# Attention start in a new order, Q from three f32r products, value products four steps behind

## The chip, the cores and the metric
The kernel runs on one core of a Trainium2 chip. The metric is the device time of one execution in microseconds (us). TensorE (PE) multiplies and writes to PSUM, VectorE (DVE), ScalarE (ACT) and GpSimd (POOL) work on tiles, SyncE (SP) issues DMAs. Each engine runs its own instructions in the order in which they are written and waits on semaphores.

## What is computed
A gated cross-attention layer, followed by a mixture of experts (8 experts, 2 per token, and one shared), both with a residual. x is 8 x 512 x 256, the context 8 x 1024 x 192, 8 heads of 64, all f32:

```python
def attention(x, context):
    q = (x @ Wq).reshape(B, Nq, HEADS, DIM_HEAD)
    k = (context @ Wk).reshape(B, context.shape[1], HEADS, DIM_HEAD)
    v = (context @ Wv).reshape(B, context.shape[1], HEADS, DIM_HEAD)
    sim = jnp.einsum('bihd,bjhd->bhij', q, k) * SCALE
    attn = jax.nn.softmax(sim, axis=-1)
    out = jnp.einsum('bhij,bjhd->bihd', attn, v)
    return out.reshape(B, Nq, HEADS * DIM_HEAD) @ Wo + bo

x = x + jnp.tanh(g_xattn[0]) * attention(_layernorm(x), ctx_768)
x = x + jnp.tanh(g_ffn[0]) * moe(_layernorm(x))
```

## The kernel before
The eight batch entries are called elements. An element has four windows, one for each pair of heads, and a window has 16 steps, t = 0 to 15: eight key chunks of 128 for each of its two heads. All engines walk the same list of windows and steps, each with its own function `element`, and constants such as `T_Q`, `T_K`, `T_MB` or `T_DEN` say at which step a side job stands. The order is thus written by hand, and semaphores hold it together.

Most products are made of f32r parts: an operand is cast to f32r (`_hi`), the rest is a second f32r operand (the low part), and a product has three terms: hi x hi, hi x low, low x hi. K and V take five f32r matmuls for their two chunks of the context's 192 rows. Q alone is a plain f32 product over two chunks of x.

In a step TensorE does the following, as far as the step has it: the score product of this step (`score_step`, two matmuls); the value product of a step `LAG` = 3 steps earlier (`pv_step`, three matmuls), which waits for `p_lo`; a row-maximum product for the next head (`max_scores`, two matmuls into `psMS`), every second step; a side job. ScalarE computes exp twice out of the same PSUM bank, to f32 (`probs`) and to f32r (`p_hi`); GpSimd subtracts them to `p_lo` (`low_part`). `probs` has NB = 3 buffers, `p_lo` and `p_hi` have NP = 4. VectorE reduces the row maxima (`row_max`), and after four of them TensorE turns them into a row (`max_to_row`), which VectorE puts into Q's second part (`max_row`); the score products of that head wait for it. The side jobs are Q and K of the next pair (t = 0, 1, 2), the V products of the next element (last window from t = 11, five of them; the other three at t = 0 to 2 of its first window), the transposes of the next x (third window, t = 3 and 5, copied out by VectorE's `xt_out`) and the output products of the element before (first window, t = 12 to 15). Side jobs share two PSUM banks, `psW`, by the table `bank_of`; `job` waits until the bank's last reader is done.

The softmax sums come out of the value products. Behind the last of a pair VectorE copies them (`sums_out`, into `denp`), SP spreads them with DMAs (`spread_sums`), VectorE inverts them (`sums`, `rdens`, at t = `T_DEN`: 6 in the first window for the last pair of the element before, 8 in others), two more DMAs bring them back to `denp`, and GpSimd multiplies (`norm_pair`, t = 10 or 11). The output products wait for that.

Ahead of the first element stand the loads, the layer norm of x, its transposes, Q, K, six row-maximum products, and then five V products; ScalarE and PE wait for all weights at once (`w_in`, eight loads). GpSimd fills all second parts of Q and K with zeros before the first layer norm. After the last element follow the shared expert, the routing tables and the expert tiles.

Of the kernel before, what the change touches and what calls it, by code (L numbers as in the profile page):

```python
# [19 lines left out]
F32 = mybir.dt.float32  # L20
# [7 lines left out]
P = 128  # L28
# [16 lines left out]
LAG = 3  # L45
NP = 4
# [23 lines left out]
def flamingo_layer(nc, x, ctxT, g_xattn, g_ffn, Wq, Wk, Wv, Wo, bo, gate_wT, w1T, b1, w2T, b2, ws1T, bs1, ws2T,  # L70
                   bs2, out):
    ctx = ExitStack()
    with ctx:
# [16 lines left out]
        tgbs2 = sb("tgbs2", [P, D])  # L90
# [4 lines left out]
        count_i = sb("count_i", [P, TILES], I32)  # L95
# [4 lines left out]
        ids_i = sb("ids_i", [P, BATCH, TT, 2], I32)  # L100
        pads_i = sb("pads_i", [P, 3, P], I32)
        pads = sb("pads", [P, ROWS])
        zero_rows = sb("zero_rows", [P, D])
# [19 lines left out]
        esc = sb("esc", [P, TT, E])  # L123
# [38 lines left out]
        wq = sb_a("wq", [P, DCH, INNER])  # L162
        xnT = sb_a("xnT", [P, DCH, NQ])
        xn = sb_a("xn", [P, TT, D])
        ctx_raw = xn[:].rearrange("p t d -> p (t d)")
        ctx_first = [xb[i][:].rearrange("p t d -> p (t d)") for i in (1, 2)]
# [12 lines left out]
        p_lo = sb_a("p_lo", [P, NP, NQ], F32R)  # L179
        p_hi = sb_a("p_hi", [P, NP, NQ], F32R)  # L180
        oT = sb_a("oT", [P, PAIRS, NQ])
# [14 lines left out]
        b2r = sb("b2r", [P, E, D])  # L196
        hT = sb("hT", [P, FC, NQ])
# [37 lines left out]
        psF1 = bank[0:2]  # L235
        psH, psHT, psY, psX = bank[0], bank[1], bank[2], bank[3]


        w_in, late_in, small_in = sem("w_in"), sem("late_in"), sem("small_in")
        ctx_hi_ok, ctx_lo_ok, w_hi_ok, w_lo_ok = sem("ctx_hi_ok"), sem("ctx_lo_ok"), sem("w_hi_ok"), sem("w_lo_ok")  # L240
# [7 lines left out]
        q_twice, k_twice = sem("q_twice"), sem("k_twice")  # L248
        v_full, v_sb, xt_full, xt_sb = sem("v_full"), sem("v_sb"), sem("xt_full"), sem("xt_sb")
# [35 lines left out]
        N_W, N_SMALL = 8, 6  # L285
# [5 lines left out]
        def _(sp):  # L291
            def load_ctx(b):

                need(sp, xt_full, b * DCH + DCH)
                sp.dma_start(ctx_raw, ctxT[b, 0:P, :]).then_inc(ctx_in, 16)
# [10 lines left out]
            sp.dma_start(w_raw[2], Wv[0:P, :]).then_inc(w_in, 16)  # L306
            for i in range(2):
                sp.dma_start(w_raw[3][REST * i:REST * i + REST, :], Wv[P:DC, :]).then_inc(w_in, 16)
            sp.dma_start(wo[:], Wo.rearrange("(c p) n -> p c n", p=P)).then_inc(w_in, 16)
# [35 lines left out]
            sp.wait_ge(ids_const, 4)  # L345
# [109 lines left out]
        def _(pool):  # L455
# [88 lines left out]
            for b in range(BATCH):  # L544
                element(b, b == 0, b == BATCH - 1)
# [1085 lines left out]
```

## Time and profile before
| what | value |
|---|---|
| runs, median (lowest to highest) | 1529.54 us (1528.89 to 1532.67) |
| the profiled execution: time, span | 1531.84 us, 1529.8 us |
| busy: TensorE, VectorE, ScalarE, GpSimd | 95%, 58%, 57%, 64% of the span |
| mean granted TensorE clock | 0.987 |

The span is that of the program's instructions; the time of the execution contains 2 us around it. A TensorE product is pipelined, so a row's duration overlaps the next; what a product holds the engine for is read from start to start. In a row the idle time ahead of an instruction stands in square brackets, with what ended it.

### The profile page before, as it was taken

Reading aid. Unit: us, or ns where it says so; the run is one execution under the profiler, and the core shown is the slowest. Engines: PE = TensorE matmul, PEld = TensorE weight load, DVE = VectorE, ACT = ScalarE, POOL = GpSimd, SP = SyncE. Lnnn points to the kernel's source line nnn. Section 1 sums busy time; section 2 is a strip of 40 time slices with the busy share of each in tenths; the row PEclk is TensorE's granted clock in tenths of the full one; section 3 lists DMA queues with packets and bytes.
Section 4 is the critical chain, followed back from the end, with each engine's and each line's share of the span. In section 5 each row is a group of like instructions: output and inputs, shape, how many; then the busy total and the mean of one; then the engine's idle time right before and its main releaser. Section 6 shows DMA issues by size and latency. Waiting matters only on the chain. (4 is left out here: it accounts for less than half of the span.)

```text
span 1529.8 us, 21143 instructions
## 1 busy us (share of the span) xinstructions
PE 1460.2 (95%) x6137; PEld 1087.3 (71%) x6137; DVE 882.9 (58%) x1415; ACT 874.7 (57%) x1626; POOL 986.3 (64%) x861
## 2 busy tenths in 40 slices
PE   3899999999999999999999999999779999999998
PEld 1677777777777777777777777777555767767655
DVE  5567666866776776677677768665332222222245
ACT  2488778768767866876787787687212222222221
POOL 3287578778858867886885887689425666444300
PEclk8799999999999999999999999999999999999999
DMA  5112113112312211221131121117742122212181
GB/s 137 28 28 68 36 43 102 45 29 56 90 31 60 84 49 29 84 77 29 42 97 36 43 74 45 29 37 240 196 125 63 63 66 66 66 63 66 42 308 66
DMA packets 56444, 112.35 MB, mean 73 GB/s; under 512 B 19844, under 2 KB 25476, under 8 KB 56080
## 3 DMA queue, kind: packets, MB, share of 16 engines
q1 hardware_dynamic: 39088, 79.20, 18.1%
q0 software_dynamic: 8992, 18.96, 3.9%
q10 hardware_dynamic: 8256, 12.86, 2.6%
q8 instruction: 55, 0.90, 0.3%
q14 instruction: 53, 0.43, 0.1%
HBM read 60.60 MB, written 25.08 MB: 56 GB/s over the span
## 5 line engine op out<-in xcount | busy, mean ns | idle before, releaser
L496 POOL TENSOR_TENSOR p_lo<-probs,p_hi 128x512 fp32r<-128x512 f32 x512 | 665.6, 1316 | 259.3 <-ACT p_hi L656 257.2
L972 DVE TENSOR_REDUCE mcol<-psMS 128x1 fp32r<-128x1024 f32 x256 | 313.3, 1224 | 152.8 <-PE psMS L1325 150.0
L654 ACT ACTIVATE probs<-bank 128x512 f32<-128x512 f32 x512 | 307.4, 600 | 143.6 <-PE bank L1353 131.8
L656 ACT ACTIVATE p_hi<-bank 128x512 fp32r<-128x512 f32 x512 | 305.1, 596 | 0.0
L1352 PE MATMUL bank<-q,k 128*128 128x512 f32 x512 | 224.4, 438 | 0.6
L1366 PE MATMUL bank<-p_hi,v_hi 128*128 128x512 f32 x512 | 204.7, 400 | 5.8 <-POOL p_lo L496 5.7
L1353 PE MATMUL bank<-q,k 128*128 128x512 f32 x512 | 202.2, 395 | 0.0
L1368 PE MATMUL bank<-p_lo,v_hi 128*128 128x512 f32 x512 | 201.5, 394 | 0.0
L1367 PE MATMUL bank<-p_hi,v_lo 128*128 128x512 f32 x512 | 200.5, 392 | 0.0
L1325 PE MATMUL psMS<-k,q 128*128 128x512 f32 x512 | 163.2, 400 | 7.9 <-DVE mcol L972 5.6
L571 POOL DMA_INDIRECT y_dram<-ys,id_i x72 | 70.6, 980 | 115.5 <-DVE ys L1218 113.1
L1528 PE MATMUL bank<-w,xsT 128*128 x288 | 137.2, 599 | 2.6 <-DVE hid L1210 2.0
L1210 DVE TENSOR_TENSOR hid<-bank,b1r 128x512 f32<-128x512 f32 x72 | 49.8, 691 | 152.7 <-PE bank L1537 144.3
L1545 PE MATMUL bank<-w,hidT 128*128 x576 | 136.4, 380 | 1.1 <-ACT hidT L791 0.8
L1352 PEld LDWEIGHTS bank<-q,k 128*128 128x128 f32 x512 | 96.5, 188 | 38.3 <-DVE q L978 8.2
L1366 PEld LDWEIGHTS bank<-p_hi,v_hi 128*128 128x128 f32 x512 | 96.0, 188 | 37.8 <-POOL p_lo L496 17.2
L1325 PEld LDWEIGHTS psMS<-k,q 128*128 128x128 f32 x512 | 96.7, 190 | 33.1 <-issue 11.5
L791 ACT ACTIVATE hidT<-bank 128x512 f32<-128x512 f32 x72 | 43.0, 597 | 134.1 <-PE bank L1545 134.1
L1353 PEld LDWEIGHTS bank<-q,k 128*128 128x128 f32 x512 | 96.6, 189 | 24.3 <-issue 7.4
L1545 PEld LDWEIGHTS bank<-w,hidT 128*128 128x128 f32 x576 | 103.8, 190 | 12.9 <-issue 1.7
L1368 PEld LDWEIGHTS bank<-p_lo,v_hi 128*128 128x128 f32 x512 | 96.0, 188 | 22.5
L1367 PEld LDWEIGHTS bank<-p_hi,v_lo 128*128 128x128 f32 x512 | 96.2, 188 | 21.5
(186 smaller groups left out, 2151.7 us busy)
## 6 DMA issues: line engine op xcount, KB each, us to landing
k<-k SPq DMA_DIRECT2D x64, 256.0 KB, 3.7
q<-q SPq DMA_DIRECT2D x64, 128.0 KB, 2.3
denp<-rden_dram SPq DMA_DIRECT2D x64, 128.0 KB, 2.9
w<-y_dram SPq DMA_DIRECT2D x16, 512.0 KB, 10.4
xb<-in_x SPq DMA_DIRECT2D x8, 512.0 KB, 4.3
xn_dram<-xn SPq DMA_DIRECT2D x8, 512.0 KB, 5.0
xn2T_dram<-xn2T SPq DMA_DIRECT2D x8, 512.0 KB, 3.3
sT<-xn2T_dram SPq DMA_DIRECT2D x8, 512.0 KB, 7.6
```

Of the source, the lines that this page charges most:

```text
L496: nc.gpsimd.tensor_tensor(p_lo[:, n % NP, :], probs[:, n % NB, :], p_hi[:, n % NP, :].bitcast(F32), ALU.subtract).then_inc(p_lo_ok, 1)
L654: nc.scalar.activation(probs[:, n % NB, :], psS[n % 2], ACT.Exp, scale=SCALE).then_inc(exp_done, 1)
L656: nc.scalar.activation(p_hi[:, n % NP, :], psS[n % 2], ACT.Exp, scale=SCALE).then_inc(p_hi_ok, 1)
L972: nc.vector.reduce_max(mcol[:, h % 2, t:t + 1], psMS[:], AX.X).then_inc(mx_done, 1)
L1325: last = nc.tensor.matmul(psM[half], q2[p % 2][e][:, 0, t * P:t * P + P], k2[p % 2][e][:, 0, KEYS * half:KEYS * half + KEYS], start=True, ...
L1352: nc.tensor.matmul(psS[n % 2], k[:, 0, cols], q[:, 0, :], start=True, stop=False)
L1353: nc.tensor.matmul(psS[n % 2], k[:, 1, cols], q[:, 1, :], start=False, stop=True).then_inc(s_full, 1)
L1366: nc.tensor.matmul(psO[h % 2][:], hi, p_hi[:, n % NP, :], start=(c == 0), stop=False)
L1367: nc.tensor.matmul(psO[h % 2][:], lo, p_hi[:, n % NP, :], start=False, stop=False)
L1368: nc.tensor.matmul(psO[h % 2][:], hi, p_lo[:, n % NP, :], start=False, stop=(c == CC - 1)).then_inc(pv_done, 1)
L1528: last = nc.tensor.matmul(psH[:], xsT[:, c, :], w1[:, bass.ds(e, 1), c * FF:c * FF + FF].rearrange("p a f -> p (a f)"), start=(c == 0), st ...
L1545: last = nc.tensor.matmul(psY[:, 0:D], hidT[:, f, :], w2[:, bass.ds(e, 1), f * D:f * D + D].rearrange("p a d -> p (a d)"), start=(f == 0), ...
```

## The change
- Q: Wq and the transposed x get hi and low parts (`wq_hi`, `wq`, `xnT_hi`, `xnT`). `q_product` has six f32r matmuls in place of two f32 ones. `xt_out` casts and then subtracts. In the start ScalarE does the casts, and GpSimd subtracts Wq and Wv.
- `LAG` 3 to 4, `p_hi` with five buffers, `p_lo` with four (NL). The V products of the next element are four in its last window ahead (t = 12 to 15) and four in its first; `T_O7` and `T_DEN` of the first window move by one step, and `bank_of` gives the fourth V product the other bank.
- The start: separate semaphores for Wk, Wq, Wv and Wo; K products stand ahead of Q, which goes to a bank of `psMS`; row-maximum products and V products alternate, four V and five maxima ahead of the first element; GpSimd fills half of the second parts ahead of the layer norm and the rest later. The small loads move from ScalarE's queue to SP's.
- Some constants lie in the place of other tiles; `tgbs2` is loaded and scaled after the attention; `logits` takes the place of `esc`.

```diff
-LAG = 3
-NP = 4
+LAG = 4
+NP = 5
+NL = 4
...
+        def q_bank(b, p):
+            return psM[0] if b == 0 and p == 0 else psW[bank_of("q", p, 0)][:]
...
@@ GpSimd
+            pool.wait_ge(wq_hi_ok, 1)
+            nc.gpsimd.tensor_tensor(wq[:], wq_raw, wq_hi[:].bitcast(F32), ALU.subtract).then_inc(wq_lo_ok, 1)
+            for i in range(2):
+                pool.wait_ge(w_hi_ok, i + 3)
+                nc.gpsimd.tensor_tensor((wv0, wv1)[i][:], w_raw[2 + i], (wv0_hi, wv1_hi)[i][:].bitcast(F32), ALU.subtract
+                                        ).then_inc(wv_lo_ok, 1)
+            second_parts(1)
...
-                need(pool, pv_done, n - NP + 1)
+                need(pool, pv_done, n - NL + 1)
...
@@ ScalarE, the start
-            act.wait_ge(w_in, 16 * N_W)
+            act.wait_ge(wk_in, 16 * 3)
             nc.scalar.copy(wk0_hi[:], w_raw[0]).then_inc(w_hi_ok, 1)
             nc.scalar.copy(wk1_hi[:], w_raw[1]).then_inc(w_hi_ok, 1)
             ctx_high(0, 1)
-            act.wait_ge(init, 14)
-            q_out(0, 0)
-            for half in range(KH):
-                k_out(0, 0, half)
+            act.wait_ge(wq_in, 16)
+            nc.scalar.copy(wq_hi[:], wq_raw).then_inc(wq_hi_ok, 1)
+            for c in range(DCH):
+                act.wait_ge(xt_full, c + 1)
+                nc.scalar.copy(xnT_hi[:, c, :], psW[bank_of("xt", 0, c)][:]).then_inc(xt_hi_ok, 1)
+            act.wait_ge(wv_in, 16 * 3)
             nc.scalar.copy(wv0_hi[:], w_raw[2]).then_inc(w_hi_ok, 1)
             nc.scalar.copy(wv1_hi[:], w_raw[3]).then_inc(w_hi_ok, 1)
+            act.wait_ge(init, 7)
+            k_out(0, 0, 0)
+            q_out(0, 0)
+            k_out(0, 0, 1)
...
@@ VectorE
             def xt_out(b, c):
                 dve.wait_ge(xt_full, b * DCH + c + 1)
-                nc.vector.tensor_copy(xnT[:, c, :], psW[bank_of("xt", 0, c)][:]).then_inc(xt_sb, 1)
+                need(dve, q_full, b * PAIRS)
+                nc.vector.tensor_copy(xnT_hi[:, c, :], psW[bank_of("xt", 0, c)][:]).then_inc(xt_hi_ok, 1)
+                dve.wait_ge(xt_hi_ok, b * DCH + c + 1)
+                nc.vector.tensor_tensor(xnT[:, c, :], psW[bank_of("xt", 0, c)][:], xnT_hi[:, c, :].bitcast(F32), ALU.subtract
+                                        ).then_inc(xt_sb, 1)
...
@@ TensorE
                 for c in range(DCH):
-                    last = nc.tensor.matmul(ps[:], wq[:, c, p * P:p * P + P], xnT[:, c, :], start=(c == 0),
-                                            stop=(c == DCH - 1))
+                    nc.tensor.matmul(ps, wq_hi[:, c, heads], xnT_hi[:, c, :], start=(c == 0), stop=False)
+                    nc.tensor.matmul(ps, wq_hi[:, c, heads], xnT[:, c, :], start=False, stop=False)
+                    last = nc.tensor.matmul(ps, wq[:, c, heads], xnT_hi[:, c, :], start=False, stop=(c == DCH - 1))
                 last.then_inc(q_full, 1)
...
-            pe.wait_ge(w_in, 16 * N_W)
-            q_product(0, 0)
             pe.wait_ge(w_lo_ok, 2)
             for half in range(KH):
                 k_product(0, 0, half)
-            pe.wait_ge(init, 14)
-            for j in range(TT * KH):
-                max_scores(0, 0, j)
+            pe.wait_ge(wq_lo_ok, 1)
+            q_product(0, 0)
+            pe.wait_ge(init, 7)
+            pe.wait_ge(q_lo_ok, 2)
+            pe.wait_ge(wv_lo_ok, 2)
+            pe.wait_ge(v_init, 2)
+            for t in range(TT - 1):
+                max_scores(0, 0, KH * t)
+                v_product(0, t)
+            max_scores(0, 0, KH * (TT - 1))
             max_to_row(0, 0)
-            for j in range(TT * KH, WIN - T_MS):
-                max_scores(0, 0, j)
-            pe.wait_ge(w_lo_ok, 4)
-            pe.wait_ge(v_init, 2)
-            for c in range(CC - LAG):
+            max_scores(0, 0, KH * TT)
+            for c in range(TT - 1, CC - LAG):
                 v_product(0, c)
...
-T_O, T_O7, T_O0, T_SUM, T_DEN, T_NORM, T_OUT, T_RES = 4, 3, 16, 5, (6, 8), (10, 11), (12, 13, 14, 15), 14
+T_O, T_O7, T_O0, T_SUM, T_DEN, T_NORM, T_OUT, T_RES = 4, 4, 16, 5, (7, 8), (10, 11), (12, 13, 14, 15), 14
...
     if kind == "v":
-        return (0, 1, 0, 0, 1, 0, 0, 0)[which]
+        return (0, 1, 0, 1, 0, 0, 0, 0)[which]
```

VectorE in the first window of the fourth element, from the second half of K (`k_10`, `k_11`) to the inverse of the sums, before:

```order
L951 TENSOR_TENSOR k_11<-bank,k_11 64x512 [waits k_sb]
L972 TENSOR_REDUCE mcol<-psMS 128x1 [waits ms_full]
L988 COPY denp<-bank 64x512 [waits o_norm,pv_done]
L917 TENSOR_TENSOR pos<-bank,run 128x32 [waits run_ok,r_full]
L919 TENSOR_TENSOR run<-run,bank 128x8 [waits r_read]
L972 TENSOR_REDUCE mcol<-psMS 128x1 [waits ms_full,m_full]
L978 TENSOR_TENSOR q_01<-bank,ident 4x512 [waits m_full]
L995 RECIPROCAL rdens<-dens 128x8 [waits rdens_out,dens_in]
L972 TENSOR_REDUCE mcol<-psMS 128x1 [waits ms_full]
```

and there now:

```order
L984 TENSOR_TENSOR k_11<-bank,k_11 64x512 [waits k_sb]
L1009 TENSOR_REDUCE mcol<-psMS 128x1 [waits ms_full]
L989 TENSOR_TENSOR v_lo<-bank,v_hi 128x4x2x64 [waits v_sb]
L1025 COPY denp<-bank 64x512 [waits o_norm,pv_done]
L950 TENSOR_TENSOR pos<-bank,run 128x32 [waits run_ok,r_full]
L952 TENSOR_TENSOR run<-run,bank 128x8 [waits r_read]
L1009 TENSOR_REDUCE mcol<-psMS 128x1 [waits ms_full,m_full]
L1015 TENSOR_TENSOR q_01<-bank,ident 4x512 [waits m_full]
L1009 TENSOR_REDUCE mcol<-psMS 128x1 [waits ms_full]
L1032 RECIPROCAL rdens<-dens 128x8 [waits rdens_out,dens_in]
```

The low part of the fourth V product now stands ahead of `sums_out` (`denp`), and the inverse stands behind one more row maximum.

VectorE in the third window, around the second half of the transposed x, before:

```order
L972 TENSOR_REDUCE mcol<-psMS 128x1 [waits ms_full,m_full]
L988 COPY denp<-bank 64x512 [waits o_norm,pv_done]
L962 COPY xnT<-bank 128x512 [waits xt_full]
L978 TENSOR_TENSOR q_01<-bank,ident 4x512 [waits m_full]
L972 TENSOR_REDUCE mcol<-psMS 128x1 [waits ms_full]
```

and there now:

```order
L1009 TENSOR_REDUCE mcol<-psMS 128x1 [waits ms_full,m_full]
L1025 COPY denp<-bank 64x512 [waits o_norm,pv_done]
L996 CAST xnT_hi<-bank 128x512 [waits q_full,xt_full]
L998 TENSOR_TENSOR xnT<-bank,xnT_hi 128x512 [waits xt_hi_ok]
L1015 TENSOR_TENSOR q_01<-bank,ident 4x512 [waits m_full]
L1009 TENSOR_REDUCE mcol<-psMS 128x1 [waits ms_full]
```

One more instruction stands ahead of `max_row` (`q_01`), for which the next head's scores wait.

TensorE in the start, from the first row-maximum product on (`psMS`), before:

```order
L1325 MATMUL psMS<-k_00,q_00 128x512 [waits k_lo_ok,q_twice,init]
L1325 MATMUL psMS<-k_00,q_00 128x512
L1325 MATMUL psMS<-k_00,q_00 128x512 [waits mx_done,k_lo_ok,q_twice]
L1325 MATMUL psMS<-k_00,q_00 128x512
L1325 MATMUL psMS<-k_00,q_00 128x512 [waits mx_done,k_lo_ok,q_twice]
```

and now:

```order
L1370 MATMUL psMS<-k_00,q_00 128x512 [waits v_init,q_twice,wv_lo_ok,k_lo_ok,q_lo_ok,init]
L1370 MATMUL psMS<-k_00,q_00 128x512
L1354 MATMUL bank<-wv_hi,ctx_hi 128x512 [waits k_lo_ok,ctx_lo_ok,ctx_hi_ok]
L1355 MATMUL bank<-wv,ctx_hi 128x512
L1356 MATMUL bank<-wv_hi,ctx 128x512
L1357 MATMUL bank<-wv_hi,ctx 128x512
L1358 MATMUL bank<-wv,ctx 128x512
L1370 MATMUL psMS<-k_00,q_00 128x512 [waits mx_done,k_lo_ok,q_twice]
```

A V product of five matmuls now stands between two maxima.

## Rows read from the trace of the kernel before
**Rows 1.** Order of time, TensorE, a Q and a K product: start, us, engine, line.

```profile
307.06 1.88 PE L1287 MATMUL bank<-xnT,wq 128*128 128x512 f32 x4
...
309.01 0.39 PE L1353 MATMUL bank<-q,k 128*128 128x512 f32 x1
...
312.21 0.39 PE L1301 MATMUL bank<-ctx,wk_hi 128*128 128x512 f32 x1
312.44 0.39 PE L1302 MATMUL bank<-ctx,wk 128*128 128x512 f32 x1
```

**Rows 2.** Waits of 80 to 1020 us: us in total, times, longest.

```profile
PEld bank L1366 <- POOL p_lo L496: 11.0, 21, 0.9
...
PE bank L1309 <- DVE v_lo L956: 4.5, 7, 0.9
...
PE bank L1366 <- POOL p_lo L496: 2.8, 8, 0.5
```

**Rows 3.** Order of time, VectorE and TensorE, third window of the fourth element.

```profile
516.38 0.69 DVE L962 COPY xnT<-bank 128x512 f32<-128x512 f32 x1
...
517.13 0.63 PE L1325 MATMUL psMS<-k,q 128*128 128x512 f32 x2
517.84 0.50 PE L1352 MATMUL bank<-q,k 128*128 128x512 f32 x1
```

**Rows 4.** One line each, VectorE: ns of one, lowest/median/highest, first and last start.

```profile
L956 DVE TENSOR_TENSOR v_lo<-bank,v_hi x64: 677/692/694, 44.4 to 967.5; 128x512 fp32r<-128x512 f32 x64
...
L930 DVE CAST slot_i<-slot_now x8: 171/1036/1181, 329.1 to 1119.3; 128x8 uint32<-128x8 f32 x8
```

**Rows 5.** Order of time, first window of the sixth element; last row: DMAs that touch `denp`.

```profile
845.26 0.18 DVE L995 RECIPROCAL rdens<-dens 128x8 f32<-128x8 f32 x1
846.29 1.23 DVE L972 TENSOR_REDUCE mcol<-psMS 128x1 fp32r<-128x1024 f32 x1 [0.84 <-PE psMS L1325]
...
846.88 1.09 SPq L338 DMA_DIRECT2D denp<-rden_dram  x2
...
851.93 1.28 POOL L489 TENSOR_TENSOR oT<-oT,denp 128x512 f32<-128x512 f32 x1
...
852.55 0.39 PE L1368 MATMUL bank<-p_lo,v_hi 128*128 128x512 f32 x1
853.27 1.99 PE L1339 MATMUL bank<-wo,oT 128*128 128x256 f32 x8 [0.33 <-POOL oT L489]
...
DMA to landing us min/median/max: 1.7/2.8/6.7
```

**Rows 6.** Order of time, VectorE and TensorE, last window of the fifth element.

```profile
691.62 0.69 DVE L956 TENSOR_TENSOR v_lo<-bank,v_hi 128x512 fp32r<-128x512 f32 x1
...
691.65 0.40 PE L1332 MATMUL bank<-ident,mcol 128*4 128x512 f32 x1
692.45 0.47 PE L1309 MATMUL bank<-wv_hi,ctx_hi 128*128 128x512 f32 x1 [0.40 <-DVE v_lo L956]
```

**Rows 7.** Order of time, the start; second row: its last number is us to landing.

```profile
2.45 0.79 ACTq L601 DMA_DIRECT2D wq<-in_Wq  x1
...
wq<-in_Wq ACTq DMA_DIRECT2D x1, 512.0 KB, 11.4
...
8.85 1.04 ACT L616 CAST ctx_hi<-xb 128x1024 fp32r<-128x1024 f32 x1 [0.71 <-DMA xb<-in_ctxT]
...
27.69 0.70 PE L1325 MATMUL psMS<-k,q 128*128 128x512 f32 x2 [2.20 <-DVE k L951]
...
45.02 0.63 PE L1310 MATMUL bank<-wv,ctx_hi 128*128 128x512 f32 x1
45.44 0.63 PE L1311 MATMUL bank<-wv_hi,ctx 128*128 128x512 f32 x1
...
54.96 0.63 PE L1352 MATMUL bank<-q,k 128*128 128x512 f32 x1
```

**Rows 8.** Busy time by stretch, PE to POOL, granted TensorE clock, DMA share, GB/s.

```profile
29.40:56.60 27.20, 19.00 (x40) 12.28 (x41) 12.68 (x21) 3.48 (x7) 0.00 (x0) 0.50 0.09 27
```

More of the change, by code:

```diff
@@ L178, in flamingo_layer @@
         probs = sb_a("probs", [P, NB, NQ])
-        p_lo = sb_a("p_lo", [P, NP, NQ], F32R)
+        wq_raw = probs[:, 0:DCH, :]
+        p_lo = sb_a("p_lo", [P, NL, NQ], F32R)
         p_hi = sb_a("p_hi", [P, NP, NQ], F32R)
+        wq_hi = sb_a("wq_hi", [P, DCH, INNER], F32R)
+        xnT = sb_a("xnT", [P, DCH, NQ], F32R)
         oT = sb_a("oT", [P, PAIRS, NQ])
@@ L196, in flamingo_layer @@
         b2r = sb("b2r", [P, E, D])
+        tgbs2 = sb("tgbs2", [P, D])
         hT = sb("hT", [P, FC, NQ])
@@ L460, in _, with second_parts @@
             nc.gpsimd.memset(minus_half[:], -0.5).then_inc(init, 1)
-            nc.gpsimd.iota(count_i[:], pattern=[[1, TILES]], base=0, channel_multiplier=0).then_inc(init, 1)
-            for i in range(2):
+            def second_parts(i):
                 for e in range(2):
@@ L494, in low_part @@
                 pool.wait_ge(p_hi_ok, n + 1)
-                need(pool, pv_done, n - NP + 1)
-                nc.gpsimd.tensor_tensor(p_lo[:, n % NP, :], probs[:, n % NB, :], p_hi[:, n % NP, :].bitcast(F32),
+                need(pool, pv_done, n - NL + 1)
+                nc.gpsimd.tensor_tensor(p_lo[:, n % NL, :], probs[:, n % NB, :], p_hi[:, n % NP, :].bitcast(F32),
                                         ALU.subtract).then_inc(p_lo_ok, 1)
@@ L874, in route @@
                     at(3)
-                    step(nc.vector.tensor_tensor(score[:], esc[:], over_last(rsum[:], E), ALU.mult))
+                    step(nc.vector.tensor_tensor(score[:], logits[:], over_last(rsum[:], E), ALU.mult))
                     at(4)
@@ L1012, in element @@
                             slots_read(b - 1)
+                        if first and w == 0 and t == 0:
+                            row_max(0, 0, KH * TT + KH)
                         if t < T_MS:
@@ L1367, in pv_step @@
                 nc.tensor.matmul(psO[h % 2][:], lo, p_hi[:, n % NP, :], start=False, stop=False)
-                nc.tensor.matmul(psO[h % 2][:], hi, p_lo[:, n % NP, :], start=False, stop=(c == CC - 1)).then_inc(pv_done, 1)
+                nc.tensor.matmul(psO[h % 2][:], hi, p_lo[:, n % NL, :], start=False, stop=(c == CC - 1)).then_inc(pv_done, 1)
             def element(b, first, last):
@@ L1380, in element @@
                             pv_step(b - 1, STEPS + s - LAG)
+                        if first and w == 0 and t == 0:
+                            max_scores(0, 0, KH * TT + KH)
                         if t < T_MS:
```

141 lines of the change are left out of this document (78 added, 63 removed).

## The prediction
> **What bounds the kernel now.** I read the page first, then the waits, then the order of time at the places that the diff touches. From about 55 us to 1045 us eight batch elements run, and TensorE sets the pace there: its products start every 0.23 us, one behind the other [rows 1], and all that it waits for between 80 and 1020 us is a few us per cause: the V products for VectorE's `v_lo` 4.5 us in 7 times, the value products for GpSimd's `p_lo` 2.8 us in 8 [rows 2]. So in this phase work taken off TensorE counts in full, and so does a wait that is added to it. Ahead of it lies the start, in which TensorE mostly waits until the first score product. The expert phase at the end is left alone but for the load and the scaling of `tgbs2`, which move behind the attention. VectorE waits there for the first expert tile anyway, and I cost them at nothing; without that cover it would be a few tenths of a us.
>
> **Q of three terms.** Before, a Q product is two f32 matmuls, four records: they start at 307.06, and the second matmul behind them at 309.01, so with one f32r spacing of 0.23 taken off they hold TensorE 1.72 us [rows 1]. Six f32r matmuls at the spacing of 312.21 to 312.44 take 6 x 0.23 = 1.38 us [rows 1]. Saved: 0.34 us. Of the 32 Q products one lies in the start, so 31 x 0.33 makes **-10 us**; bounds -9 and -10.5 by the reading of the spacing.
>
> **What pays for it on VectorE.** The transposed x is now cast and subtracted, two instructions for one: the cast like the copy of 516.38, 0.69 us, and the subtraction, for which the nearest row is `v_lo`, also PSUM minus SBUF on 128x512, 0.69 us as well [rows 3, 4]. That happens twice an element, in the third window. The first time VectorE waits afterwards and hides it. The second stands right ahead of `max_row`, and TensorE, done with its products at 517.13 + 0.46 = 517.59, already waits for that row until 517.84 [rows 3]. So 0.72 us an element goes straight into TensorE's wait: 7 x 0.72 = **+5 us**; bounds 0 (if the wait is swallowed later) and 9.
>
> **Value products four steps behind.** They get one step more (1.15 us or longer) for exp, `p_hi` and GpSimd's subtraction. The longest wait for `p_lo` is 0.5 us [rows 2], so all of them end. What they cost is more than their 2.8 us, since TensorE restarts after each: 21 weight loads waited [rows 2], and at 0.2 us a restart that is 2.8 + 4.2 = 7. Between 2.8 and the 11.0 us of the weight loads I take **-6.5 us**. `p_lo` keeps four buffers, so GpSimd waits for the value product of four steps earlier; TensorE issues that right behind the score, and `p_hi` takes longer than it, so this wait ends first.
>
> The last value product of an element comes one step later into the next element, behind four V products instead of three (the fifth of the last window moves there). **First window.** Here a chain runs beside TensorE: `sums_out`, a DMA, `rdens`, two DMAs, the product with `denp` on GpSimd, then the output products at t = 12. Before, `rdens` starts at 845.26, behind `max_row` of t = 6; GpSimd's product starts at 851.93, and the output product at 853.27, though TensorE could have at 852.55 + 0.23 = 852.78: it waits 0.49 us [rows 5]. Now `rdens` stands behind the row maximum of t = 7, which ended at 847.52 [rows 5]. TensorE arrives later by one V product (5 x 0.23 = 1.15) less the Q gain, 0.82 us, and this maximum with it: `rdens` at 848.34. From `rdens` to the landing took 5.0 us (second issue at about 847.4, landing 2.8 us later [rows 5]); so the landing is at 853.3, and 1.34 us later, as before between 851.93 and 853.27, the output product starts: 854.7. TensorE is there at 853.6 and waits 1.1 instead of 0.49. 7 x 0.65 = **+4.5 us**. Behind the waiting GpSimd product queue `p_lo` of t = 11 and the variance of the next element; both are needed more than a microsecond later. Bounds: 0, and +14 if a landing takes 1.4 us more than the median.
>
> **Last window.** The row-maximum product at t = 14 now needs the bank of a V product of t = 13, so it waits itself, where the V product behind it waited before. `v_lo` of t = 13 is done at 692.3; TensorE arrived at 691.65 + 0.23 and went on at 692.45 [rows 6]. Now it arrives 0.23 us earlier at the same wait: 7 x 0.23 = **+1.7 us**, 0 to 4.
>
> **The start.** The first maximum product hardly moves: Wq lands at 2.45 + 11.4 = 13.85 us; ScalarE's cast of it takes 1.04 like that of 1024 columns at 8.85, two casts of x half as much each, then VectorE's subtraction 0.69: K can start at about 16.4 [rows 4, 7]. Ten K and six Q matmuls at the half level's 0.43 [rows 7] end at 23.3. Four casts of q and k out of PSUM at some 0.6 each and the last subtraction, 0.69, with their hand-overs, or the copy of q by DMA beside them, put the first maximum at about 27.3; it was at 27.69. From there to the first score, at 54.96, it was 27.3 us [rows 7]: six maxima, each waiting for VectorE's reduction, then five V products at half clock. Now five maxima and four V products alternate, so that one hides the other: at the half level 5 x 0.86 + 4 x 2.15 + 0.43 = 13.3, and about 0.7 for the row to come back: 14. Then the first score is at 41.4, 13.6 us earlier. The first window pays 1.15 + 0.46 for the V product and the maximum that it takes over, and gains about 0.8 since the half level reached until 56.6 [rows 8]. **-13 us**. Bounds: -16, if the clock rises at once and VectorE's reduction and `v_lo` (1.92 a turn) set the pace, and -9, if the two wait for each other. GpSimd's new subtractions of Wq and Wv, four times 512 columns at the 1.3 of its other products from 15 us on, end near 20.4, ahead of their readers, and its zero fills and constants follow in time that it idled away before. The routing constants now stand on VectorE between the last of these `v_lo` and the first maximum of the element; the V products of t = 0 to 2 queue behind them, for which the bound has room. The small loads move from ScalarE's queue to the end of SP's, where nothing but `tanh` needs them; on SP the stores of the pads and zeros wait for these constants, and q's second copy for the next pair queues behind them, which is read only from t = 5 on.
>
> For the clock the row is: granted 0.50, the 1.2 GHz level, from 29.4 to 56.6 us, after TensorE had mostly waited for copies and maxima [rows 8]. The Trainium skill, page TensorE: Matmul & The Clock Gate, section HAM oscillation, says that waits between bursts of products take the clock back to half, and the trace agrees. By that rule the pause between Q and the first maximum costs the full level again, as I assume; without it the start would gain an estimated 2 us more.
>
> **The sum.** -13 - 10 - 6.5 + 5 + 4.5 + 1.7 = -18.3 us. The profiled execution took 1531.84 us with a span of 1529.8; it becomes 1513.5. The median of the runs, 1529.54, lies 2.3 us below the profiled one: forecast **1511 us**.
>
> **Rivals.**
> (a) The added waits are swallowed, since VectorE and GpSimd have slack after each. For it: no engine but TensorE is busy all the time; against: all three places already wait. Without the three plus terms: -29.5, so 1500.
> (b) The wait for `p_lo` comes back as a wait of the score product for `p_hi`, since ScalarE's exp may not run more than three steps ahead of GpSimd. For it: `probs` keeps three buffers; against: after a GpSimd stall TensorE has two scores and two value products to issue first. It returns the 6.5: 1518.
> (c) Slower than before: the sums' round trip in the first window. Its landings reach 6.7 us where the median is 2.8 [rows 5]. Each us more costs 7 us. It decides from 18.3 / 7 = 2.6 us more per element; at 3.9 more in each the time would be 1511 + 27 = 1538.
> (d) VectorE's new subtraction is held up by GpSimd. The cast of `slot_i` took 0.17 us once and over a microsecond as a rule [rows 4], so something holds VectorE up here; for the subtraction ahead of `max_row` as much would be at most one GpSimd product, 1.3 us: +9, 1520. Against it: `v_lo`, the same form, never took more than 0.694 [rows 4]. The Trainium skill, page SBUF — State Buffer, section SBUF: two separate sides, says that VectorE and GpSimd lock one pair of ports against each other where VectorE reads two operands from SBUF; this one reads one from PSUM, and by that rule it is spared.
> (e) The change does not do what it says: the three terms stream no faster, or the start is bound by loads. Without the Q term 1521.
>
> **How the numbers follow.** Forecast 0.50, (a) 0.15, (b) 0.12, (c) 0.05, (d) 0.05, (e) 0.08, and 0.05 for less than a third of the gain. About 0.3%, 4.6 us, is what a measurement of this kernel can tell from no change; so faster means below 1525. All but (c) and the rest lie there, less their own spread: faster 0.88, same 0.07, slower 0.05. The range of 8 in 10 reaches from about (a) to about (e) and leaves out (c) and the tails: 1501 to 1522.
>
> **What would show it.** Right: the first score near 41 us with max and V products alternating; Q as six records 0.23 apart; no wait of TensorE for `p_lo`; an element some 0.6 us shorter than before; waits of about 1 us for `max_row` in the third window and for GpSimd's product in the first. Wrong: a first score behind 46 us, waits of scores for `p_hi`, or a wait of over 3 us ahead of the output products.

## The result and the profile after

| | before | after |
|---|---|---|
| runs of the same chip, median | 1532.67 us | 1521.4 us (1516.27 to 1522.58) |
| ratio, 95% interval | | 0.9931 (0.9916 to 0.9946) |
| the profiled execution: time, span | 1531.84, 1529.8 us | 1522.58, 1520.8 us |

The change makes the kernel faster by 0.7%, that is 10.6 us (8.3 to 12.9), where 18.3 were forecast. (The kernel before took 1532.67 us beside these runs, 3.1 us above the 1529.54 from which the forecast of 1511 us started.) The two traces, from start to start of TensorE's score products, against the forecast's own terms by stretch:

| stretch | before | after | change | forecast |
|---|---|---|---|---|
| up to the first score | 54.96 | 43.03 | -11.9 | -13.6 |
| first window of element 0 | 30.42 | 30.80 | +0.4 | +0.6 |
| rest of element 0, elements 1 to 4 | 611.04 | 605.68 | -5.4 | -3.6 |
| elements 5 and 6 | 260.05 | 263.65 | +3.6 | -1.5 |
| element 7, three windows | 93.11 | 93.64 | +0.5 | -0.4 |
| its last window to the end | 480.28 | 483.94 | +3.7 | 0 |

(Outside the start the forecast's terms make -5.3 us for seven elements, 0.76 each; they are spread over the stretches roughly, so the column makes -18.5 and not -18.3. The spreading leaves out one thing: a V product, 5 x 0.23 = 1.15 us, moves from each last window into the next first one. Element 0 loses one and element 7 gains one, which accounts for most of what these two rows are off.) The start gave 1.7 us less than forecast, and two places gave time back that the forecast had at nothing. Elements 1 to 4 became 0.70 us shorter on the mean, near the forecast 0.76; but 0.2 of it is a late landing in the trace of before (element 4, see below). All windows of an element, typical lengths: 38.1, 27.7, 28.9, 35.5 us before, and 39.7, 26.6, 29.1, 34.4 after, together 0.4 less.

**The start**, in order of time (start, us, engine, line); it answers to [rows 7]:

```profile
2.45 0.79 ACTq L632 DMA_DIRECT2D probs<-in_Wq  x1
...
15.89 1.04 ACT L764 CAST wq_hi<-probs 128x1024 fp32r<-128x1024 f32 x1 [2.22 <-DMA probs<-in_Wq]
16.84 1.06 ACT L767 CAST xnT_hi<-bank 128x512 fp32r<-128x512 f32 x2
...
17.45 1.29 DVE L1121 TENSOR_TENSOR xnT<-bank,xnT_hi 128x512 fp32r<-128x512 f32 x2 [2.52 <-ACT xnT_hi L767]
...
18.28 0.77 PE L1343 MATMUL bank<-ctx_hi,wk_hi 128*128 128x512 f32 x1 [5.76 <-DVE xnT L1121]
...
29.22 1.19 PE L1370 MATMUL psMS<-k,q 128*128 128x512 f32 x2 [4.36 <-DMA q<-q]
...
43.03 0.63 PE L1397 MATMUL bank<-q,k 128*128 128x512 f32 x1
```

The chain is the forecast one: Wq, its cast, the casts of x, VectorE's subtraction, K. But Wq is there at 15.9 us and not at 13.85, so K starts at 18.28 instead of 16.4. From the first maximum to the first score it takes 13.8 us, forecast 14. TensorE's granted clock falls in the pause ahead of that maximum, to 0.50 from 29 to 34 us; it is back at 0.93 from 34 to 36 and at 1.00 from 36 to 40, and at 0.50 again from 42 to 44. The forecast's sum had the half level all the way. In the fast stretch TensorE waits for VectorE instead, by the trace 0.21, 0.57, 1.32 and 0.40 us, so that 13.8 and 14 agree in part by luck.

**A steady element.** The waits of TensorE from 80 to 1020 us (total, times, longest) answer to [rows 2]:

```profile
PE bank L1384 <- POOL oT L509: 8.3, 7, 1.6
PE bank L1377 <- DVE v_lo L989: 5.0, 7, 1.1
PE bank L1397 <- DVE q L1015: 4.7, 7, 0.7
PE bank L1343 <- issue: 2.7, 6, 0.5
PE psMS L1370 <- DVE mcol L1009: 2.5, 2, 1.9
```

The value products' waits for `p_lo` are gone. The first three lines are the forecast ones: the output product, the fourth window's `v_lo`, the row in the third window. The last two were not forecast. These five are all of TensorE's waits there; no score waits for `p_hi`. In order of time, in elements 3 and 4; they answer to [rows 1, 3, 5]:

```profile
576.49 1.26 POOL L509 TENSOR_TENSOR oT<-oT,denp 128x512 f32<-128x512 f32 x1 [0.76 <-DMA denp<-rden_dram]
...
577.80 1.56 PE L1384 MATMUL bank<-wo,oT 128*128 128x256 f32 x6 [1.12 <-POOL oT L509]
...
590.62 0.40 PE L1331 MATMUL bank<-xnT_hi,wq_hi 128*128 128x512 f32 x1
590.85 0.39 PE L1332 MATMUL bank<-xnT,wq_hi 128*128 128x512 f32 x1
...
592.01 0.40 PE L1397 MATMUL bank<-q,k 128*128 128x512 f32 x1
...
632.66 0.50 PE L1397 MATMUL bank<-q,k 128*128 128x512 f32 x1 [0.67 <-DVE q L1015]
...
646.25 2.40 POOL L503 TENSOR_TENSOR xb<-xb,tgbo 128x1024 f32<-128x1024 f32 x1
...
646.41 3.32 DVE L969 TENSOR_TENSOR ctx<-xn,ctx 64x1024 fp32r<-64x1024 f32 x1
...
648.78 0.63 PE L1370 MATMUL psMS<-k,q 128*128 128x512 f32 x2
649.83 0.47 PE L1343 MATMUL bank<-ctx_hi,wk_hi 128*128 128x512 f32 x1 [0.42 <-issue]
```

Q holds TensorE 592.01 - 590.62 = 1.39 us, as forecast. The last four rows are the beginning of a fourth window: the K product reads the next context's low part, which VectorE ends at 646.41 + 3.32 = 649.73; TensorE could have started K at 648.78 + 0.46 = 649.24 and starts at 649.83, 0.59 us later. The same rows before give 0.17, since Q took 0.33 us longer there and VectorE 3.12:

```profile
662.76 3.12 DVE L936 TENSOR_TENSOR ctx<-xn,ctx 64x1024 fp32r<-64x1024 f32 x1
...
665.35 0.63 PE L1325 MATMUL psMS<-k,q 128*128 128x512 f32 x2
665.98 0.47 PE L1298 MATMUL bank<-ctx_hi,wk_hi 128*128 128x512 f32 x1
```

**Element 5, second window:** the sums are late.

```profile
733.73 3.53 SPq L350 DMA_DIRECT2D dens<-denp  x2
...
739.24 0.20 DVE L1032 RECIPROCAL rdens<-dens 128x8 f32<-128x8 f32 x1 [3.32 <-DMA dens<-denp]
...
740.32 1.21 DVE L1009 TENSOR_REDUCE mcol<-psMS 128x1 fp32r<-128x1024 f32 x1
...
741.68 0.70 PE L1370 MATMUL psMS<-k,q 128*128 128x512 f32 x2 [1.86 <-DVE mcol L1009]
```

The two DMA issues take 3.53 us on SyncE instead of 1.1, VectorE waits 3.3 us for the landing, a row maximum is queued behind, and TensorE waits for it. The window takes 28.66 us where 26.6 is usual; that of element 6 27.45. From 733 to 737 us the DMA queues show, besides the sums, a packet on a queue that the profile calls instruction (3.9% of 16 engines' 4 us, so 2.5 us), and the sums land after 4.6 us:

```profile
q8 instruction: 1, 0.02, 3.9%
...
dens<-denp SPq DMA_DIRECT2D x2, 2.0 KB, 4.6
```

The same shows in all fifteen traces: between 60 and 1045 us SyncE has 59 issues that take over 1.3 us, and each of them overlaps such a packet; of its 4774 shorter issues 384 do, 8%. No run moves these packets, so that they cause the long issues is likely and not shown.

**The last window of element 7:** GpSimd stands in front of the sums' way back with the low probabilities queued behind it.

```profile
1060.13 1.26 POOL L509 TENSOR_TENSOR oT<-oT,denp 128x512 f32<-128x512 f32 x1 [3.55 <-DMA denp<-rden_dram]
...
1062.67 0.80 PE L1411 MATMUL bank<-p_hi,v_hi 128*128 128x512 f32 x1 [3.55 <-POOL p_lo L516]
```

Up to the last value product this window takes 30.7 us, against 28.45 before. The clock falls too: 0.64 from 1060 to 1066 us, and 0.50 from 1082.8 to 1088, after the output product has waited 3.0 us for GpSimd's product. Before, the first of these falls is missing (1.00), and the second reads 0.65 from 1093.1 to 1098.

### The profile page after: what moved, and what is told of

Read it like the earlier page. It is cut to its first block and busy times, and to the rows that moved or that the text cites. A ratio compares the mean times of both kernels' runs of the same rounds, so it can differ in the third digit from the quotient of the medians.

```text
span 1520.8 us, 21308 instructions
## 1 busy us (share of the span) xinstructions
PE 1443.6 (95%) x6201; PEld 1101.9 (72%) x6201; DVE 886.0 (58%) x1427; ACT 875.8 (58%) x1629; POOL 993.2 (65%) x864
## 5 line engine op out<-in xcount | busy, mean ns | idle before, releaser
L1397 PE MATMUL bank<-q,k 128*128 128x512 f32 x512 | 213.6, 417 | 4.7 <-DVE q L1015 4.7
L1398 PE MATMUL bank<-q,k 128*128 128x512 f32 x512 | 202.4, 395 | 0.0
L1397 PEld LDWEIGHTS bank<-q,k 128*128 128x128 f32 x512 | 96.4, 188 | 39.6 <-DVE q L1015 16.4
```

Of the source, the lines that this page charges most:

```text
L1397: nc.tensor.matmul(psS[n % 2], k[:, 0, cols], q[:, 0, :], start=True, stop=False)
L1398: nc.tensor.matmul(psS[n % 2], k[:, 1, cols], q[:, 1, :], start=False, stop=True).then_inc(s_full, 1)
```

## The experiments

A ratio is to the kernel before on the same chip. "Against after" is that ratio less 0.9931, times 1532 us; with both intervals it is uncertain by some 3.5 us, so single terms rest on the windows of the traces and only larger sums on the times.

**1. The inverse one step earlier**

```diff
-T_DEN = (7, 8)
+T_DEN = (6, 8)
```

> The changed kernel with the inverse of the first window's sums back at t = 6 instead of 7. In the changed kernel's trace the first output product of an element waits 1.0 to 1.55 us for GpSimd's product, and the inverse starts 2.5 to 3.1 us after its sums have landed, behind the row maximum of t = 7. Theory (the sums' chain is delayed by the place of the inverse): the inverse starts some 1 to 2.5 us earlier, the wait falls back to 0.3 to 0.5 us, an element's first window shortens by 0.6 to 0.8 us, and the time falls by 7 x 0.65 = 4.5 us. Rival (the wait is set by the DMAs or by GpSimd's own queue): the wait stays over 0.9 us and the time stays within 1.5 us.

Ratio 0.9907 (0.9892 to 0.9923), -3.7 us against after. The first windows fall from 39.7 to 38.9 us, and the wait to what it was before [rows 5]:

```profile
574.75 1.56 PE L1384 MATMUL bank<-wo,oT 128*128 128x256 f32 x6 [0.34 <-POOL oT L509]
```

The theory holds: the wait came from the place of the inverse.

**2. Q of two f32 products**

```diff
-  three f32r matmuls for each chunk: hi x hi, hi x low, low x hi
+  nc.tensor.matmul(ps, wq_hi[:, c, heads].bitcast(F32), xnT_hi[:, c, :].bitcast(F32), ...)
```

> The changed kernel with Q again as two f32 products, of the high parts alone: the low parts of Wq and of x are still made, but not multiplied. Theory A (the Q term counts in full): 31 times 0.33 us come back, the time rises by 10 us, and each window is 0.33 us longer. Theory B (part of it was swallowed): in the fourth window the first K half waits 0.43 us behind the second low part of the context in the changed kernel, and 0.04 before; with the slower Q that wait goes away, so only three windows of an element lengthen, by 0.33 us each, and the time rises by 7 us. Rival (three terms stream no faster): no change.

0.9987 (0.9973 to 1.0001), +8.6 us against after. The four windows take 40.2, 26.9, 29.4, 34.3 us: 0.3 to 0.5 more in three of them, and nothing more in the fourth. The K wait is gone from the waits, which are all of TensorE's of 80 to 1020 us here:

```profile
PE bank L1383 <- POOL oT L509: 9.3, 7, 1.5
PE bank L1376 <- DVE v_lo L989: 4.9, 7, 1.1
PE bank L1396 <- DVE q L1015: 4.7, 7, 0.7
```

Theory B: the saving of Q counts in three windows of four, some 24 x 0.32 = 7.7 us. It is the windows that say so; the time, 8.6, can't tell 7.7 from 10.

**3. The transposed x cast, not subtracted**

```diff
-  cast to xnT_hi, wait, subtract to xnT
+  nc.vector.tensor_copy(xnT_hi[:, c, :], psW[bank_of("xt", 0, c)][:]).then_inc(xt_sb, 1)
```

> The changed kernel without the subtraction behind the cast of the transposed x in elements 1 to 7: the low part of x is left as the start wrote it, so Q of these elements is not exact. VectorE then does one 0.69 us instruction there, as before. Theory (the second instruction goes straight into TensorE's wait for the row): the wait of 0.67 us ahead of the score at t = 8 of the third window falls to about 0.1, the third window shortens by 0.6 us, the time falls by 4 to 5 us. Rival (swallowed later): the third window shortens, but the fourth waits that much longer for the context's low part, and the time stays within 1.5 us.

0.9909 (0.9892 to 0.9927), -3.4 us against after. The third window falls by 0.59 us in each of the seven elements that transpose a next x (from 29.12 to 28.53 us in elements 1 to 6), and no other window grows beyond its scatter: 7 x 0.59 = 4.1 us. The theory holds.

**4. Value products three steps behind**

```diff
-LAG = 4, NP = 5, T_O7 = 4, T_DEN = (7, 8), fourth V product in the other bank
+LAG = 3, NP = 4, T_O7 = 3, T_DEN = (6, 8), fifth V product in the other bank
```

> The changed kernel with value products three steps behind again: four buffers of the high probabilities, five V products ahead and three in the first window, the inverse of the first window's sums at t = 6, as before. The new start and the three-term Q stay. Theory (as predicted): the waits for the low probabilities return with 6.5 us, the waits of the output product and of the fourth window go, 4.5 + 1.7: the time changes by less than 1.5 us. Rival A (the waits for the low probabilities cost only what TensorE's products show, 2.8 us, or come back elsewhere): 3 to 6 us faster than the changed kernel. Rival B (their restarts cost all that the weight loads show, 11 us): 5 us slower.

0.9934 (0.9919 to 0.9949), +0.5 us against after. The windows take 37.8, 27.4, 29.2, 35.3 us: the first shorter by 1.9, the second and fourth longer by 0.8 and 0.9. The waits are back:

```profile
PE bank L1411 <- POOL p_lo L516: 3.5, 8, 1.0
...
PEld bank L1411 <- POOL p_lo L516: 11.8, 22, 1.4
```

As forecast, the lag as it was done is worth nothing; with the inverse at its earlier place it is worth some 4 us, the difference between run 1 and this one.

**5. The casts of x ahead of that of Wq, in the start**

```diff
-  ScalarE: wait for Wq; cast Wq; cast both halves of x
+  ScalarE: cast both halves of x; wait for Wq; cast Wq
```

> The changed kernel, but in the start ScalarE casts the two halves of the transposed x ahead of Wq instead of behind it. In the changed kernel's trace Wq lands at 15.9 us, its cast ends at 16.9, the casts of x follow, VectorE's subtraction ends at 18.2 and only then the K products start, at 18.28, since both of their banks still hold the transposed x. Theory (the start is late by the wait for Wq that stands ahead of x): the casts of x start at 13.7, K starts at about 16.3, the first score product comes 1.5 to 2 us earlier, at 41 to 41.5, and the time falls by 1.5 to 2 us. Rival (GpSimd's subtraction of Wq, 2.4 us, or the copy of q by DMA then holds Q or the first maximum): K moves, the first score less than 0.7 us, and so does the time.

```profile
16.23 0.77 PE L1343 MATMUL bank<-ctx_hi,wk_hi 128*128 128x512 f32 x1 [3.66 <-DVE xnT L1121]
...
40.78 0.63 PE L1397 MATMUL bank<-q,k 128*128 128x512 f32 x1
```

K starts at 16.23 although Wq landed at 16.28, the latest of all traces, and the first score comes 2.2 us earlier than after. With the casts of x behind that of Wq, K starts 2.4 us behind Wq's landing in all ten traces. So the chain through Wq did set the start of K. Part of the 2.2 us is scatter: the first score comes at 40.8 to 43.1 us in those ten, and at 39.5 to 40.9 in the three with the casts ahead (runs 5, 11, 13). The time, 0.9936 (0.9913 to 0.9959), doesn't show the gain; in this trace element 5 took 133.9 us, its second window 30.2. There TensorE's wait for the maximum is 1.83 us, much as after, but the granted clock is 0.50 from 741.5 to 744.9.

**6. Four expert loads behind the attention**

```diff
-FIRST_W2 = 4, and four more entries in T_WEIGHTS: (3, 10) to (3, 13)
+FIRST_W2 = 0
```

> The changed kernel with the four loads of expert weights that stand at t = 10 to 13 of the last element's last window moved behind the attention, to the four others of their kind. From the start of that window to its last output products the changed kernel's trace has 46.0 us against 43.6 before, and from there to the end 437.9 against 436.7; in that window the sums' way back needs 6.4 us to land behind those loads, GpSimd waits 3.5 us for it with the low probabilities queued behind, and TensorE waits 3.5 us for these. Theory (the end gives back some 4 us through this collision): the landing takes 3 us, TensorE's wait falls below 1 us, the stretch falls to 43 us or less, the half clock behind it gets shorter, and the time falls by 3 to 5 us. Rival (the sums' own length sets it, or the difference of the two ends is by chance): the stretch stays over 45 us and the time within 1.5 us.

```profile
1054.00 1.27 POOL L509 TENSOR_TENSOR oT<-oT,denp 128x512 f32<-128x512 f32 x1
1055.23 5.02 POOL L516 TENSOR_TENSOR p_lo<-probs,p_hi 128x512 fp32r<-128x512 f32 x4
```

GpSimd no longer waits, and the last value product comes 26.8 us after the window's start instead of 30.7. But the output products then wait 4.4 us instead of 3.0, and 440.5 us instead of 437.9 follow; the time, 0.9924 (0.9907 to 0.9942), is -1.1 us against after, where 3 to 5 were expected. The collision is shown, its price in time is not.

**7. The next context's second part one step earlier**

```diff
-T_CTX_HI, T_CTX_LO = (8, 14), (9, 15)
+T_CTX_HI, T_CTX_LO = (8, 13), (9, 14)
```

> The changed kernel with the second part of the next context cast and subtracted one step earlier in the third window (t = 13 and 14 instead of 14 and 15). In the changed kernel the first K product of the fourth window waits 0.43 to 0.47 us for this subtraction, which was ready in time before, when Q took 0.33 us longer. Theory (this wait takes back a part of the Q term): the wait goes, the fourth window shortens by 0.4 us, the time falls by 6 x 0.45 = 2.7 us. Rival (the subtraction, 3.3 us there, now holds up the row maximum of t = 15 and the next product for maxima instead): a new wait of the same size, and no change.

```profile
647.47 0.47 PE L1397 MATMUL bank<-q,k 128*128 128x512 f32 x1 [0.52 <-ACT p_hi L682]
```

0.9956 (0.9939 to 0.9972), +3.8 us against after: a miss. The fourth window falls by 0.7 us and the K wait goes, but the third grows by 0.7, since ScalarE's cast now stands in front of an exp, and a score waits for `p_hi`. In element 0 the third window grows by 1.65; the rest of the 3.8 us the windows don't show.

**8. The kernel before, with the late loads**

```diff
-FIRST_W2 = 4, and four more entries in T_WEIGHTS: (3, 10) to (3, 13)
+FIRST_W2 = 0
```

> The kernel before with the same four loads of expert weights moved behind the attention: the counterpart of the run of the changed kernel with late loads. Theory (the collision is there before, but smaller, since the loads are issued 1 us later against the sums' way back): the stretch from the last window's start to the last output products falls from 43.6 us by 1 to 2 us, and the time by 1 to 2 us; the difference of the two kernels with late loads is then larger than that of the two kernels themselves, by some 2 us. Rival (both kernels lose the same by it): it falls as much as in the changed kernel, and the difference stays at 10 to 11 us.

0.9999 (0.9987 to 1.001): no change. The last window up to its last value product falls from 28.45 to 27.4 us, but the first output product comes 44.8 us after the window's start instead of 43.6, and 440.1 us follow it instead of 436.7. With late loads the two kernels differ by 27.4 - 26.8 there, without by 2.3 the other way: the collision is worse in the changed kernel. By the times the theory misses: with late loads they differ by 11.5 us, without by 10.6. The first score came at 52.48 us, with the clock back at the full level from 48.5 us on and not from 56.7, so the start varies by 2 us from one execution to the next.

**9. The small loads back on ScalarE's queue**

```diff
-sp.dma_start(gains, tgbo, gate, bs1c)    (five loads)
+act.dma_start(gains, tgbo, gate, bs1c)   (behind Wq)
```

> The changed kernel with the five small loads back on ScalarE's queue behind Wq, where they stood before; SyncE's queue then holds the same DMAs in the same order as before. Two effects of the move are in question. First, Wq: it landed at 13.5 and 13.9 us in the two traces of the kernel before, and at 15.0 to 16.3 in eight of the changed one and its variants, and K starts 2.4 us behind it. Theory: the small loads on the other queue run beside Wq and delay it; it lands below 14.2 us, K starts at about 16.3, the first score product comes at 40.5 to 41.2. Second, SyncE: in the traces a few of its issues take 2 to 3.5 us instead of 0.6, in the changed kernel at the queue's places 241 and 284 (the sums of pair 0 of elements 5 and 6, which hold up VectorE's inverse, the row maximum and TensorE's maximum product by up to 2.1 us), before at the places 193, 260 and 277. Theory (the place in the queue decides): the long issues go back to 193, 260 and 277, the second windows of elements 5 and 6 fall to 26.6 us and that of element 4 rises. Together 3 to 5 us faster than the changed kernel. Rival (other traffic decides, by time): Wq stays near 15.5, the long issues stay with elements 5 and 6, no change of time.

0.9922 (0.9907 to 0.9938), -1.4 us against after. Wq still lands at 14.97 us, at the early end of the new traces but more than 1 us later than in both old ones, so the small loads are not what delays it. The late sums stay with element 5 (27.4 us) and leave element 6 (26.6):

```profile
732.93 3.10 SPq L345 DMA_DIRECT2D dens<-denp  x2
```

It is the 236th issue here and was the 241st, so the same DMA, and not a place in the queue: both theories fell.

**10. The inverse and the second transpose one step from where they were**

```diff
-T_DEN = (7, 8),  T_XT = (3, 5)
+T_DEN = (6, 8),  T_XT = (3, 6)
```

> The changed kernel with two places changed: the inverse of the first window's sums at t = 6 instead of 7, and the second transpose of the next x, with its cast and subtraction on VectorE, at t = 6 instead of 5 of the third window, so behind the row instead of ahead of it. Nothing is left out. Theory (both terms were real and separate): the inverse gives 4 us as in the run with it alone, the row comes in time, the third window falls from 29.1 to 28.5 us as in the run without the subtraction, 4 us more: 7 to 8 us faster than the changed kernel, 18 faster than before. Rival (the second place's wait moves on, to the row maximum of t = 7 or to the bank of the transpose): the third window stays over 29.0 us and only the 4 us of the inverse remain.

0.9851 (0.9833 to 0.9869), median 1506.48 us: -12.3 us against after, more than expected, and faster than both kernels with nothing left out. Elements 2 to 5 take 127.4 to 127.6 us. The third window falls by 0.7 to 1.0 us in elements 2 to 6, the fourth by 0.6 to 0.8 in five elements of six; there the context's low part now starts ahead of GpSimd's addition:

```profile
638.57 1.44 DVE L969 TENSOR_TENSOR ctx<-xn,ctx 64x1024 fp32r<-64x1024 f32 x1
...
638.87 3.42 POOL L503 TENSOR_TENSOR xb<-xb,tgbo 128x1024 f32<-128x1024 f32 x1
```

**11. All repairs together, and the second window's inverse at t = 9**

```diff
-T_DEN = (7, 8),  T_XT = (3, 5)
+T_DEN = (6, 8), but 9 in the second window,  T_XT = (3, 6), and runs 5, 6, 9
```

> The changed kernel with the small repairs together: the inverse of the first window at t = 6 and of the second at t = 9, the second transpose at t = 6, ScalarE's casts of x ahead of that of Wq in the start, the small loads back on ScalarE's queue, and the four last expert loads behind the attention. Theory (the terms add): 4 us from the first window, 4 from the third, 2 to 3 from the start, 2 to 3 from the late sums in the second windows, 1 to 3 at the end of the attention: 12 to 16 us faster than the changed kernel, 1505 to 1510 us. Rival (the places wait for each other, as in the run with the context one step earlier): less than 8 us.

0.9846 (0.9827 to 0.9864), -13 us against after: within the theory's 12 to 16, but no more than run 10 gave with two of these repairs, so the terms don't add. The first score comes at 39.54 us, but the second window grows from 26.6 to 27.5 us: the inverse at t = 9 holds up the row for the next head, and the score behind it waits 0.5 to 1.8 us in all eight elements:

```profile
PE bank L1397 <- DVE q L1015: 6.7, 8, 1.8
```

**12. GpSimd's addition away from the context's low part**

```diff
-if w == 2 and t == T_RES: residual(b)
+if (w, t) == ((2, T_RES) if last else (3, 13)): residual(b)
```

> The changed kernel with GpSimd's addition of the output bias to x (128 x 1024, 2.4 us, t = 14 of the third window) moved to t = 13 of the fourth window, but for the last element. In the changed kernel VectorE's low part of the next context (two operands in SBUF) takes 3.3 us where it runs into this addition, 1.2 us where it meets no GpSimd work, and the first K product of the fourth window waits 0.45 us for its end. Theory (GpSimd's addition holds VectorE up there, and that takes back a part of what Q gains): the low part takes 1.2 to 2 us, the K wait of six elements goes, the fourth window falls from 34.4 to 33.7 to 34.0 us, 3 to 4 us faster than the changed kernel. Rival (the low probabilities before and behind it hold VectorE up as long, or the addition delays the low probabilities at its new place): the wait stays or moves, no change.

```profile
645.50 2.23 DVE L969 TENSOR_TENSOR ctx<-xn,ctx 64x1024 fp32r<-64x1024 f32 x1
```

The low part takes 2.23 us instead of 3.32, no K product waits any more, and the fourth window falls by 0.4 us on the mean (0.0 to 0.8). So GpSimd's addition was what TensorE waited for. The time, 0.9944 (0.9929 to 0.9959), is +2 us against after, which is no gain: V products now wait 0.2 to 0.4 us in three elements, and what is left is below what the times can tell.

**13. Run 10 and the order of casts**

> The changed kernel with the three edits that gave something and did not meet: the inverse of the first window at t = 6, the second transpose at t = 6 of the third window, and ScalarE's casts of x ahead of that of Wq in the start; nothing is left out. Theory (they add): the two places gave 12 us, the start 2 to 2.6: 14 us faster than the changed kernel, a ratio to the kernel before of 0.982 to 0.985. Rival (the earlier start only lets other waits grow, as in the run of the cast order alone, where the time stayed): the first score comes at 40 us and the time stays at that of the two places, 0.985 or above.

0.985 (0.9837 to 0.9863): the time of run 10 (0.9851), so the rival. The first score comes at 40.89 us, but in this trace the second window of element 5 takes 30.2 us, with a granted clock of 0.50 from 731.9 to 735.3, and elements 5 and 6 131.6 and 130.6. So no time shows what the earlier start is worth.

## Why the prediction was right in sign and wrong in size

The two traces differ by 9.1 us, 9.2 less than forecast. The items below explain some 8.6 of it: 1.5 in the start, 2.3 of Q, 2.2 of late sums and 3.7 at the end were missing, while the subtraction cost 0.9 less and the value products gave 0.2 more.

- **Start, -13:** -11.5 with the first window. The step "K can start at about 16.4" failed: the forecast took Wq's landing of [rows 7], 13.85 us, and it was 15.9; K follows 2.4 us behind. In the traces of the new start Wq landed between 15.0 and 16.3, in two of the old one at 13.5 and 13.9. Why is open; it isn't the small loads (run 9). The order of the casts avoids it (run 5). The alternation came as forecast, the half clock only in part, and the 14 us from the first maximum on came out in part by luck. With one pair of traces the size is loose: the first score lay at 55.0 and 52.5 us in the two old traces and at 40.8 to 43.1 in ten new ones.
- **Q, -10:** the step "31 x 0.33" failed in a quarter of the windows. In the fourth, TensorE ran into the context's low part and waited 0.59 us, where it had lost 0.17 before. The six products themselves took 1.39 us, as forecast. Measured: 7.7 us by the windows, 8.6 by the time (run 2). The forecast asked which wait ends last for the operations that the change adds, and not for the operation behind the one that it shortens.
- **Cast and subtraction, +5:** 4.1 us by the windows, 3.4 by the time (run 3). Right.
- **Value products -6.5, first window +4.5, last window +1.7:** together -0.3 forecast, -0.5 measured (run 4); the first window alone 3.7 to 5.6 (run 1). The 0.2 us a restart in the first of these terms stands in no row, and no run takes it apart. Right in sum, as was the wait of 0.64 us for `v_lo` (in six elements of seven), forecast 0.40 + 0.23.
- **The sums outside the first window, no term:** elements 5 and 6 of this trace are 5.1 us off the forecast, and 3.0 of it are these. Rival (c) had the mechanism, late landings, and looked for it at the output products. They struck at VectorE's inverse in the second window, 2.1 and 0.9 us. Such a landing was there before too, in element 4 (that window 28.51 instead of 27.7), so 2.2 us are left. In the eleven traces with four steps and the inverse at t = 8 of that window, element 5 lost 0 to 3.6 us to it, element 6 mostly 0.9. The 3.6 us (runs 5 and 13) are a wait as long as here and 3.4 us of half clock behind it, which the same wait did not bring in the other traces.
- **The end, at nothing:** +3.7 in this trace, the largest miss. Of it 2.3 lie ahead of the last value product and are the collision with the expert loads (runs 6, 8). For the rest one trace of before is too little: what follows the first output product took 436 to 440.5 us in all runs, with either kernel.
- **Rivals (a), (b), (e):** the added waits were not swallowed (8.3, 5.0 and 4.7 us in the list above), and none for `p_hi` came. The time is that of (e), 1521, by chance: Q's products did stream faster. A part of (e)'s condition was met, since the start did wait for a load, but that cost 1.9 us and not 10.
- **Rival (d)** said that GpSimd would hold VectorE up. The new subtraction was spared, as expected, 0.69 us each. But the context's low part was not: 1.2 us alone, 3.32 beside GpSimd's addition. It ran 1.08 us on from that one's end at 648.65. In run 10 it starts first, takes 1.44, and the addition 3.42 instead of 2.40. The Trainium skill, page SBUF — State Buffer, section SBUF: two separate sides, says that of a VectorE instruction with two operands in SBUF and a GpSimd instruction that reads SBUF, the one that starts first keeps the shared ports to its end; the rows agree in both orders.

## What to carry to other kernels

When a step on the bounding engine gets shorter, look for what its next instruction needs: a neighbour that was just in time is now late, and takes the saving back. A side job that stands on a second engine one step ahead of an urgent instruction costs its full length; behind it, it may cost nothing, and here two such moves (run 10, 12.3 us) were worth as much as the whole change (10.6). Where an engine waits in order for a DMA, count the landing's spread at every such place, not its median at one.

## What the hardware showed that was not expected

- A few of SyncE's issues take 1.5 to 3.5 us instead of 0.6, mostly the same DMAs of one program (those of the sums of elements 5 and 6 in most traces of the new order, of element 4 in both of the old one). Their place in the queue does not decide it (run 9). All 59 that take over 1.3 us overlap a packet on a queue called instruction, here one of 2.5 us; that it is the cause was not tested.
- VectorE and GpSimd can swap who pays by a few tenths of a us in arrival. With GpSimd 0.16 us ahead VectorE took 3.32 us; with VectorE 0.30 us ahead (run 10) it took 1.44, and the fourth window lost 0.7 us of length that no one had aimed at.
- The same wait of TensorE, 1.8 to 1.9 us for a maximum in element 5, was followed by 3.4 us at a granted clock of 0.50 in two traces (runs 5, 13) and by 1.00 in three (after, runs 3, 6).
